# A graph attention kernel: row and block numbers of the second edge stage copied by ScalarE into rings at fixed addresses

## What was changed

ScalarE's staging of a step copies, beside the source indices, the row numbers into a ring `lo` and the block numbers, made relative to the step's class by an added bias, into a ring `hi_rel`; the semaphore `staged` counts after the last of the three. Both rings have five places at addresses that are known when the program is built. VectorE's one-hot and its two compares read the rings. They load no register for the set of edges any more, the compares lose the added operand, and the one-hot gets a wait for `staged`. Staging runs four steps ahead in place of three.

```diff
--- before.py
+++ after.py
@@ -60,7 +60,7 @@
 CN = CB * NB
 XSTEPS = XEP // XT + CLASSES - 1
 XRING = 5
-XAHEAD = 3
+XAHEAD = 4
 KEY0 = 8192
 YSLOTS = 5
 HID = 2 * D
@@ -1368,6 +1368,8 @@
         sb, ps, sem = scope(ctx)
         idx = sb("xidx", [P, XRING, XT], I32)
         msg = sb("xmsg", [P, XRING, XT, XROW])
+        lo = sb("xlo", [P, XRING, XT])
+        hi_rel = sb("xhi_rel", [P, XRING, XT])
         lg = sb("xlg", [P, XRING, XT, XH])
         hot = sb("xhot", [P, XRING, XT, NB])
         hotT = sb("xhotT", [NB, 3, XT, P])
@@ -1479,8 +1481,10 @@
 
             def stage(k, w):
                 at = step_at(act, k)
-                nc.scalar.copy(idx[:, RING[w], :], xs_i[:, bass.ds(at, 1), :].rearrange("p a j -> p (a j)")) \
-                    .then_inc(staged, 1)
+                nc.scalar.copy(idx[:, RING[w], :], xs_i[:, bass.ds(at, 1), :].rearrange("p a j -> p (a j)"))
+                nc.scalar.copy(lo[:, RING[w], :], lo_all[:, bass.ds(at, 1), :].rearrange("p a j -> p (a j)"))
+                nc.scalar.activation(hi_rel[:, RING[w], :], hi_all[:, bass.ds(at, 1), :].rearrange("p a j -> p (a j)"),
+                                     ACT.Identity, bias=cls_rel[:, bass.ds(k, 1)]).then_inc(staged, 1)
 
             def keep_turned(k, w):
                 act.wait_ge(hot_turned, k + 1)
@@ -1528,9 +1532,8 @@
             PER = 5
 
             def one_hot(k, w):
-                at = step_at(dve, k)
-                V.tensor_tensor(hot[:, RING[w], :, :], bcast(node_p, 1, XT),
-                                bcast(lo_all[:, bass.ds(at, 1), :].rearrange("p a j -> p (a j)"), 2, NB),
+                dve.wait_ge(staged, k + 1)
+                V.tensor_tensor(hot[:, RING[w], :, :], bcast(node_p, 1, XT), bcast(lo[:, RING[w], :], 2, NB),
                                 ALU.is_equal).then_inc(hot_ready, 1)
 
             def add(k, bank):
@@ -1551,14 +1554,12 @@
 
             def step(k, w, visit, first):
                 u = RING[w % SPAN]
-                at = step_at(dve, k)
                 ch = Chain(dve, chain, PER * k)
-                blk = bcast(hi_all[:, bass.ds(at, 1), :].rearrange("p a j -> p (a j)"), 2, CB)
-                first_of = cls_rel[:, bass.ds(k, 1)]
-                ch.also(V.scalar_tensor_tensor(hi[:], blk, first_of, bcast(bid_p, 1, XT), ALU.add, ALU.is_equal))
+                blk = bcast(hi_rel[:, u, :], 2, CB)
+                ch.also(V.tensor_tensor(hi[:], bcast(bid_p, 1, XT), blk, ALU.is_equal))
                 if not first:
                     dve.wait_ge(widened, k)
-                ch.link(V.scalar_tensor_tensor(hi_p, blk, first_of, bcast(bid_p, 1, XT), ALU.add, ALU.is_equal))
+                ch.link(V.tensor_tensor(hi_p, bcast(bid_p, 1, XT), blk, ALU.is_equal))
                 dve.wait_ge(dst_picked, k + 1)
                 V.tensor_tensor(prod[:], psD[:, 0:XT * CF].rearrange("p (j b f) -> p j b f", j=XT, b=CB),
                                 bcast(hi[:], 3, 2 * XH), ALU.mult).then_inc(picked_read, 1)
```

## The program it belongs to

```python
h = (x_flat @ W_gat).reshape(M, HEADS, NUM_EXPERTS)
e = leaky_relu(a_src[src] + a_dst[dst], negative_slope=0.2)
ee = exp(e - e_max[dst])
denom = segment_sum(ee, dst)
agg = segment_sum(h[src] * (ee / denom[dst])[:, :, None], dst) + b_gat
scores = layernorm(agg).mean over heads         # top 2 of 4, softmax
hh = gelu(x @ W1[e] + b1[e]);  out += g[e] * (hh @ W2[e] + b2[e])
```

## Baseline

| what | us |
|---|---|
| median of 3 timed runs | 4171.85 |
| lowest, highest | 4165.95, 4173.73 |
| span of the profiled execution | 5269.4 |
| TensorE busy in it (matmuls) | 3476.8 (66%) |
| VectorE busy | 3039.4 (58%) |
| GpSimd busy | 2649.1 (50%) |
| ScalarE busy | 1492.7 (28%) |

### One profiled run, no edit

The page is one execution under the profiler, slowest core; times in us unless marked ns, Lnnn a source line. Parts: engine busy times, 40 slices in busy tenths (PEclk is TensorE's granted clock), DMA queues, the critical chain, the costliest instruction groups (busy, mean ns, idle before and its releaser), DMA issues. The chain is left out here.

```text
span 5269.4 us, 87248 instructions
## 1 busy us (share of the span) xinstructions
PE 3476.8 (66%) x16727; PEld 2890.9 (55%) x16728; DVE 3039.4 (58%) x9074; ACT 1492.7 (28%) x4965; POOL 2649.1 (50%) x2767
## 2 busy tenths in 40 slices
PE   5555555665566665666655537888888888888860
PEld 4444444444454444444444436777777777777760
DVE  5566655555565666666666665555555555555558
ACT  3222222222222222222222213333333333333310
POOL 1555555555555555555555522555555555555540
PEclk9777777777777777777777766888888888888865
DMA  5322333332333333333332242111111111111118
GB/s 121 82 78 75 84 82 81 84 84 79 82 82 99 101 101 102 100 101 101 101 84 78 77 79 49 20 20 22 20 20 22 20 20 22 20 21 21 20 16 239
DMA packets 224394, 356.43 MB, mean 68 GB/s; under 512 B 65743, under 2 KB 143761, under 8 KB 224051
## 3 DMA queue, kind: packets, MB, share of 16 engines
q0 software_dynamic: 114560, 234.67, 19.2%
q1 hardware_dynamic: 100624, 109.13, 7.5%
q10 hardware_dynamic: 8867, 9.05, 0.6%
HBM read 294.17 MB, written 45.66 MB: 64 GB/s over the span
## 5 line engine op out<-in xcount | busy, mean ns | idle before, releaser
L791 POOL DMA_INDIRECT msg<-table,idx x1680 | 1630.7, 971 | 1305.1 <-ACT rel L806 844.6
L1466 POOL DMA_INDIRECT xmsg<-xtable,xidx x1060 | 1002.8, 946 | 889.0 <-ACT xidx L1482 589.7
L1159 PE MATMUL psS_e<-msg,hot 128*125 128x260 f32 x3360 | 1182.9, 513 | 281.4 <-issue 162.2
L1159 PEld LDWEIGHTS psS_e<-msg,hot 128*125 128x125 f32 x3360 | 815.5, 254 | 512.3 <-issue 337.3
L888 DVE TENSOR_TENSOR room<-room,psS_e 125x260 f32 x842 | 356.5, 423 | 361.7 <-remote 180.9
L1024 DVE TENSOR_TENSOR msg<-msg,psW_e 128x1024 f32<-128x1024 f32 x420 | 509.5, 1213 | 8.8 <-issue 1.1
L812 ACT CAST hotT<-psT_e 125x512 bf16<-125x512 f32 x422 | 244.7, 580 | 951.6 <-remote 649.7
L1012 DVE TENSOR_REDUCE look<-psD_e 128x32 f32<-128x96 f32 x420 | 106.6, 254 | 700.7 <-remote 553.8
L1076 PE MATMUL psD_e<-ad_b,hotT 125*128 x1684 | 133.9, 182 | 559.8 <-issue 151.3
L1655 PE MATMUL psY<-w,hid 128*125 128x256 f32 x1600 | 457.1, 447 | 56.7 <-issue 29.6
L1065 PEld LDWEIGHTS psT_e<-ident,hot 128*125 128x125 f32 x1692 | 320.7, 240 | 248.2 <-ACT hotT L812 157.7
(11 more groups left out here) (308 smaller groups left out, 4436.9 us busy)
## 6 DMA issues: line engine op xcount, KB each, us to landing
msg<-table,idx POOLq DMA_INDIRECT x1680
experts_out<-y_room SPq DMA_DIRECT2D x101, 224.0 KB
y_back<-experts_out SPq DMA_DIRECT2D x25, 896.0 KB
xmsg<-xtable,xidx POOLq DMA_INDIRECT x1060
xs<-x_all SPq DMA_DIRECT2D x100, 125.0 KB
table<-hrow SPq DMA_DIRECT2D x50, 113.8 KB
x_all<-in_x SPq DMA_DIRECT2D x5, 1120.0 KB
xin<-in_x SPq DMA_DIRECT2D x50, 112.0 KB
```

The lines of the kernel that those rows point to most:

```text
L791: nc.gpsimd.indirect_dma_start(msg[:, u, j, :], None, table[:, :], bass.IndirectOffsetOnAxis(ap=idx[:, u, j:j + 1], axis=0)).then_inc(gath ...
L1159: last = nc.tensor.matmul(psS[:, u % 2, j // GT, 0:ROW], hot[:, u, j, :], msg[:, u, j, :], start=j % GT == 0, stop=j % GT == GT - 1)
L1466: nc.gpsimd.indirect_dma_start(msg[:, u, j, :], None, xtable[:, :], bass.IndirectOffsetOnAxis(ap=idx[:, u, j:j + 1], axis=0)).then_inc(gat ...
```

## A guess before measuring

VectorE was taken as the bound at 58.2 us a trip; after the change, TensorE with waits and lower clock at 54.0. Saving 4.2 us over 25 trips, 105 us, plus 2 in the tail: 4171.85 to 4065 us, range 3975 to 4145.

## Measured

Run time went down by 4.6%.

The changed kernel takes 3977.61 us (median of 4 runs, 3976.02 to 3987.49) against 4170.0 us: a ratio of 0.954, 95% interval 0.9526 to 0.9554. That is 192 us less where 107 were forecast (4065 us). It lies inside the range of 3975 to 4145 us by less than 3 us, and the forecast itself was 87 us too high.

What follows compares the result with a forecast made beforehand.

Steps and rivals of the forecast that it cites:

- rival A: VectorE's loop end: its pause goes too, with fewer slow TensorE blocks; further 0.7 + 0.9 us a trip, 4025 us; chance 0.30.
- (b): Step 8: TensorE waits for wide products, whose exponentials come after one more table load; 0.4 us a trip.
- (c): Step 9: TensorE's products wait for VectorE's addition that keeps the output; 1.4 us a trip.
- slow block: TensorE's block of products partly at the lower clock after standing idle; 1.8 us each, one in two trips, 0.9 us.
- (a): Step 2, early after step 1 without products: TensorE waits for the last expert's activations; 1.4 us lost, 0.5 of it new.
- (d): VectorE's loop end costs it 3.3 us over a plain gap, of which about 0.7 us reaches TensorE.
- rival C: ScalarE's new 0.5 us delays TensorE in four steps with activations: 50 us, 4222 us with nothing gained elsewhere; chance 0.05.
- the cover: VectorE's one-hot wait for ScalarE's copies, made a step earlier, costs nothing; 2 us in hand.
- B: Second stage already near the gathers' 50.1 us, VectorE not the pace: gain at most 47 us, 4125 to 4172; chance 0.14.
- D: ScalarE's new activation wants its own table: two 1.28 us loads a step, about 100 us slower; chance 0.02.

Runs made afterwards that it cites:

- the second profile: The kernel before, unchanged, profiled once more: 4179.46 us, span 4177.4 us.
- the moved kernel: The changed kernel with 112 instructions that only test a semaphore already reached, run once ahead of VectorE's loop: 4043.81 us, ratio 0.9695.
- blocks only: The changed kernel, but the one-hot loads its register as before and only the compares read a ring: 4030.03 us, ratio 0.9652.
- rows only: The changed kernel, but the two compares load their register and use three operands as before; only the one-hot reads a ring: 4023.62 us, ratio 0.9636.

## Looking back

### Why the prediction was right or wrong

**The number.** The range held by a little luck: its lower end came from rival A with a trip at the gathers' pace, and the measured time lies less than 3 us above it. The gain is 8.1 us a trip where 4.2 were forecast. Of the 3.8 us between, 2.5 are the trip before and 1.3 the trip after.

**The bound.** Right: VectorE. Either load alone, taken off it, gave 144 to 151 us. Right, too, that the long pauses of the first profile were not in a timed run: the second profile's span is the timed runs'.

**The trip before.** 58.2 us forecast, 60.7 measured: this step lost 2.5 us a trip, 62 us. I had added up undisturbed steps, each at its shortest, and counted none of the waits (b) and (c), nor a slow block, for before. They were there too, and 2.1 us a trip of VectorE waiting for exponentials and for TensorE's sums with them. I priced the second kernel's waits and compared it with a kernel before without any.

**The loads.** Nearly right in size: 0.63 and 0.57 us forecast; start to start the one-hot came 0.73 us sooner (0.10 for 0.83), the compare 0.6.

**The waits after.** Right in place and nearly in size: (a) 1.16 for 1.4, (b) 0.52 for 0.4, (c) 1.02 for 1.4. For (d), 0.7 us, the moved kernel shows 1.0 us in its trips at full clock, with the second stall in it.

**The loop's end and the clock.** This is the other step that failed: the sum kept the pause, with (d), and 0.9 us of slow blocks. Neither was there: the loop's end cost 0.21 us and the granted clock was 1.00. Rival A, at 0.30, is what happened: its trip, 54.0 - 1.6 = 52.4 us, against 52.7 measured; its 4025 us is still 47 high because of the trip before. The reason that A gave, fewer instructions in VectorE's loop, is half of it: moved by 112 instructions, the same short loop pauses.

Two pages of 256 instructions and a fetch when a taken branch leaves them, as the Trainium skill has it (Runtime: NRT & Kernel Launch, Instruction fetch mechanics), was right in its kind: the loops that pause fetch five packets in each trip, the others none. If it is taken to mean that any loop inside two such pages turns cheaply, its numbers did not hold here: the 368 instructions at 14093 to 14460 lie in two of them and paused for 3.7 us.

**ScalarE.** 0.5 us a step forecast, 0.34 measured (0.53 less 0.19). Where rival C looked for a price, the copies in the kernel before cost 18 us, not 50. Its slack was real in heavy steps. What C lacked is the clock: with two more operations a step the added waits came to 0.5 us a trip and the lower clock to nearly three times that.

**The fourth step ahead.** The prediction named the cover and its loss as "each microsecond late is a microsecond of VectorE". Measured without it: 3.0 us a step of waiting, and 17.7 us a trip over the changed kernel, 460 us in all. So 30 us of waiting a trip cost 17.7, not one for one: in the changed kernel VectorE stood 10.5 us a trip for exponentials. This was the most fragile part of the change, and none of my rivals was built on it.

**Rivals B and D.** Neither happened. ScalarE's table loads are nine a trip before and after (207 and 208 in 23 trips), and none belongs to the copies or the added bias; the gathers, 40 x 1.25 us, were not reached. D's price was misplaced: 58 us of ScalarE is 100 us over the forecast trip of 54.0 us, which is the time of before, but the chances count D as slower.

### What to carry to other kernels

A register load on the engine that bounds a loop costs its whole gap, and once one of two is gone another engine may be the bound: test them one by one before adding their prices. When a value moves to another engine, how many steps ahead it is made decides the sign of the change. And compare like with like: if waits are priced for the kernel after, price them for the kernel before from the same chain. Look at single trips, and not only at their mean, to see what a wait costs by itself and what it costs once TensorE's clock falls.

### What was not expected of the hardware

- VectorE's loop pauses or does not by where it lies: the same 285 instructions turned in 0.23 us at 13955 and in 3.01 us at 14067 of the stream. Code added far ahead of a loop can bring or remove a pause of 3 us at each turn.
- The pause goes with fetches of instructions: five packets of 8192 bytes in each trip of the loops that pause, none in a trip of the others.
- Whether such a pause costs anything is a separate question: moving the loop cost 66 us in the changed kernel, and ending the pause gained nothing in the loop of the one with the compares alone on a ring.
- TensorE's clock was granted at 1.00 in this loop with 2.7 us a trip of waits between its products, and at 0.97 with 2.8, 2.9 and 3.2 us (blocks only, rows only, two more operations). Within one execution, trips of 53.2 us at 1.00 stood beside trips of 54.9 us at 0.97, and trips of 53.7 us at 1.00 beside 56.7 us at 0.94.
- One execution under the profiler had some 1100 us of pauses that another, of the same kernel, did not have (5269.4 against 4177.4 us).
